# Layer 0 attention with heads along partitions, and probabilities with keys along partitions

### Which function is being tuned?

```python
q = _ln((x @ Wq + bq).reshape(b, s1, H, HD), qn_w, qn_b)
kv = concatenate([y_main @ Wk + bk, y_main @ Wv + bv])      # y_main: the first 496 keys
k, v = _ln(kv[..., :HD], kn_w, kn_b), kv[..., HD:]
kv_dca = (y_dca @ Wkv_dca + bkv_dca)                        # y_dca: the last 16 keys
k_dca, v_dca = _ln(kv_dca[:, :, 0], kn_dca_w, kn_dca_b), kv_dca[:, :, 1]
ctx = softmax(q @ k.T * HD ** -0.5) @ v + softmax(q @ k_dca.T * HD ** -0.5) @ v_dca
return ctx @ Wo + bo                                        # added to x
```

### What does the change do?

The first stage projects with heads along partitions: for each half of the heads (an octet, 8 heads of 16 rows) and 512 tokens or keys, the variance of each head comes from a matmul with a block matrix, then follow a square root, a reciprocal of the whole 128 x 512 chunk and one pass that adds the bias and scales. Queries and keys are kept in float32 in two versions, each with every other head's 16 rows, and in a rounded version. The attention over the last 16 keys is done in this stage, with the heads in blocks of one matrix.

The second stage walks 16 quads (4 heads of one parity, one octet, one batch). Rounded scores serve only for the maximum of 496 keys; the maxima are transposed into rows of the query matrix that the other parity left free, where the key matrix holds minus one, so that the contraction over 32 rows subtracts them. Those scores are computed with keys along partitions, and the exponent is taken straight into the layout that the values need. The values carry a column of ones, which gives the sums; a matmul spreads them, and one reciprocal and one pass divide. The output projection is in the same loop. The diff is cut to its core.

```diff
+    chunks = ([("k", o, b) for o in range(OCTETS) for b in range(BATCH)] + [("l", o, 0) for o in range(OCTETS)]
+              + [("q", o, n) for o in range(OCTETS) for n in range(TOKENS // BANK)])
+    widths = {"k": BANK, "l": BATCH * LAST_KEYS, "q": BANK}
+    groups = P // H0
...
+                for n, w in enumerate(("qn_w", "kn_w", "kn_dca_w", "qn_b", "kn_b", "kn_dca_b")):
+                    sp.dma_start(rows[:, n, :], dram[w].partition_broadcast(P)).then_inc(g_loaded, 16)
+                sp.dma_start(bias[:, 0, :].rearrange("p (o u) -> p o u", u=1), dram["bq"].rearrange("(o p u) -> p o u", p=P, u=1), allow_slow_non_contiguous=True).then_inc(b_loaded, 16)
+                for n, w in ((1, "bkv"), (2, "bkv_last")):
+                    for h in range(groups):
+                        sp.dma_start(bias[h * H0:(h + 1) * H0, n, :].rearrange("p (o u) -> p o u", u=1),
+                                     dram[w].rearrange("(o h a d u) -> h a d o u", h=groups, a=2, d=H0, u=1)[h, 0], allow_slow_non_contiguous=True).then_inc(b_loaded, 16)
...
+                    if kind == "k":
+                        pool.wait_ge(normed_done, c + 1)
+                        pool.tensor_scalar(m.k_round[:, o, place(c)], normed[:, c % 3, :], columns[:, 1:2], columns[:, 4:5],
+                                           ALU.mult, ALU.add).then_inc(round_done, 1)
...
+                def project(c):
+                    kind, o, n = chunks[c]
+                    bank = project_bank[c % 2]
+                    wait_for(pe, normed_done, c - 1)
+                    of = slice(o * P, (o + 1) * P)
+                    if kind == "k":
+                        last = pe.matmul(bank[:], wk_c[:, of], ctx_t[:, place(c)], start=True, stop=True)
+                    elif kind == "l":
+                        last = pe.matmul(bank[:, 0:BATCH * LAST_KEYS], wk_last_c[:, of], last_columns(), start=True, stop=True)
+                    else:
+                        for i in range(DC):
+                            last = pe.matmul(bank[:], wq_c[:, i, of], m.x_t[:, i, place(c)], start=(i == 0), stop=(i == DC - 1))
+                    last.then_inc(projected, 1)
+
+                def variance(c):
+                    width = widths[chunks[c][0]]
+                    pe.wait_ge(squared, c + 1)
+                    wait_for(pe, rooted, c - 1)
+                    pe.matmul(variance_bank[c % 2][:, 0:width], mean[:], squares[:, c % 2, 0:width], start=True,
+                              stop=True).then_inc(variance_ready, 1)
...
+                def scores(t):
+                    b = t * P // QUERIES
+                    wait_for(pe, s_done, t - 1)
+                    for o in range(OCTETS):
+                        for n in range(PARITY):
+                            last = pe.matmul(project_bank[t % 2][:, o * P:(o + 1) * P], m.q0[:, n, o, t * P:(t + 1) * P],
+                                             k_blocks[:, o, b, :], start=(n == 0), stop=(n == PARITY - 1))
+                    last.then_inc(s_ready, 1)
+
+                def turn(t):
+                    pe.wait_ge(share_done, t + 1)
+                    wait_for(pe, turn_kept, t - 1)
+                    for o in range(OCTETS):
+                        last = pe.transpose(variance_bank[t % 2][:, o * P:(o + 1) * P], prob_n[:, t % 2, o * P:(o + 1) * P], m.ident[:])
+                    last.then_inc(turned, 1)
+
+                def out(t):
+                    b = t * P // QUERIES
+                    pe.wait_ge(turn_kept, t + 1)
+                    wait_for(pe, o_kept, t - 1)
+                    for o in range(OCTETS):
+                        last = pe.matmul(value_bank[t % 2][:, o * P:(o + 1) * P], v_blocks[:, b, o, :], prob_t[:, t % 2, o, :],
+                                         start=True, stop=True)
+                    last.then_inc(o_ready, 1)
...
+                def square(c):
+                    kind, o, _ = chunks[c]
+                    act.wait_ge(projected, c + 1)
+                    wait_for(act, variance_ready, c - 1)
+                    act.activation(squares[:, c % 2, 0:widths[kind]], project_bank[c % 2][:, 0:widths[kind]], ACT.Square,
+                                   bias=bias_c[:, kind_of[kind], o:o + 1]).then_inc(squared, 1)
+
+                def take_root(c):
+                    width = widths[chunks[c][0]]
+                    act.wait_ge(variance_ready, c + 1)
+                    wait_for(act, inverse_done, c - 1)
+                    act.activation(root[:, c % 2, 0:width], variance_bank[c % 2][:, 0:width], ACT.Sqrt,
+                                   bias=eps_column[:]).then_inc(rooted, 1)
+
+                def odd(c):
+                    kind, o, _ = chunks[c]
+                    if kind == "l":
+                        return
+                    to = m.q0 if kind == "q" else m.k0
+                    k = kind_of[kind]
+                    act.wait_ge(normed_done, c + 1)
+                    act.activation(to[:, 1, o, place(c)], normed[:, c % 3, :], ACT.Identity, bias=of_parity[:, k, 1, 1:2],
...
+                def normalise(c):
+                    kind, o, _ = chunks[c]
+                    width = widths[kind]
+                    dve.wait_ge(rooted, c + 1)
+                    wait_for(dve, normed_done, c - 1)
+                    dve.reciprocal(inverse[:, c % 2, 0:width], root[:, c % 2, 0:width]).then_inc(inverse_done, 1)
+                    dve.wait_ge(inverse_done, c + 1)
+                    if c >= 3 and chunks[c - 3][0] != "l":
+                        wait_for(dve, odd_done, both_before(c - 2))
+                        wait_for(dve, round_done, both_before(c - 2))
+                        wait_for(dve, even_done, both_before(c - 2))
+                    dve.scalar_tensor_tensor(normed[:, c % 3, 0:width], project_bank[c % 2][:, 0:width], bias_c[:, kind_of[kind], o:o + 1],
+                                             inverse[:, c % 2, 0:width], ALU.add, ALU.mult).then_inc(normed_done, 1)
+
+                def even(c):
+                    kind, o, _ = chunks[c]
+                    k = kind_of[kind]
+                    dve.wait_ge(normed_done, c + 1)
+                    if kind == "l":
+                        dve.tensor_scalar(k_last[:, o, :], normed[:, c % 3, 0:widths[kind]], columns[:, 2:3], columns[:, 5:6], ALU.mult, ALU.add
+                                          ).then_inc(own, 1)
+                        return
+                    to = m.q0 if kind == "q" else m.k0
+                    dve.tensor_scalar(to[:, 0, o, place(c)], normed[:, c % 3, :], of_parity[:, k, 0, 0:1], of_parity[:, k, 1, 0:1],
+                                      ALU.mult, ALU.add).then_inc(even_done, 1)
...
+                def shift(t):
+                    dve.wait_ge(s_ready, t + 1)
+                    s = project_bank[t % 2][:, 0:D].rearrange("p (h k) -> p h k", h=HEADS)
+                    link(dve.tensor_reduce(top[:, t % 2, :], s, AX_X, ALU.max))
+                    wait_for(dve, exp_done, t - 1)
+                    dve.tensor_tensor(shifted[:, t % 2, :].rearrange("p (h k) -> p h k", h=HEADS), s, by_head(top[:, t % 2, :]),
+                                      ALU.subtract).then_inc(s_done, 1)
+
+                def divide(t):
+                    p = prob[:, t % 2, :].rearrange("p (h k) -> p h k", h=HEADS)
+                    dve.wait_ge(exp_done, t + 1)
+                    link(dve.tensor_reduce(total[:, t % 2, :], p, AX_X, ALU.add))
+                    link(dve.reciprocal(share[:, t % 2, :], total[:, t % 2, :]))
+                    wait_for(dve, turned, t - 1)
+                    dve.tensor_tensor(prob_n[:, t % 2, :].rearrange("p (h k) -> p h k", h=HEADS), p, by_head(share[:, t % 2, :]),
+                                      ALU.mult).then_inc(share_done, 1)
...
+                for octet in range(OCTETS):
+                    for h in range(P // H0):
+                        head = octet * (P // H0) + h
+                        sp.dma_start(wo[h * H0:(h + 1) * H0, octet, :], dram["wo"][head // 4, head % 4 * V0:head % 4 * V0 + H0, :]
+                                     ).then_inc(w_loaded, 16)
+                sp.dma_start(bo[:], dram["bo"].partition_broadcast(P)).then_inc(w_loaded, 16)
+                for n, w in enumerate(("bkv", "bkv_last")):
+                    for h in range(P // H0):
+                        sp.dma_start(bv[h * H0:(h + 1) * H0, n, :].rearrange("p (o u) -> p o u", u=1),
+                                     dram[w].rearrange("(o h a d u) -> h a d o u", h=P // H0, a=2, d=H0, u=1)[h, 1], allow_slow_non_contiguous=True).then_inc(b_loaded, 16)
...
+                def score(n, u):
+                    b, octet, par = place(n)
+                    i, q = divmod(u, queries)
+                    rows = slice(i * ROWS, (i + 1) * ROWS)
+                    first = b * QUERIES + q * P
+                    wait_for(pe, top_done, n * units + u - 1)
```

(198 more changed lines are left out.)

589 lines of the change are left out of this document (301 added, 288 removed).

### What does the profiler show before the change?

The page is one execution under the profiler, slowest core; times in us unless marked ns, Lnnn a source line. Parts: engine busy times, 40 slices in busy tenths (PEclk is TensorE's granted clock), DMA queues, the critical chain, the costliest instruction groups (busy, mean ns, idle before and its releaser), DMA issues. The chain is left out here.

```text
span 2403.3 us, 43052 instructions
## 1 busy us (share of the span) xinstructions
PE 2101.8 (87%) x12466; PEld 1742.7 (73%) x12466; DVE 1583.2 (66%) x4455; ACT 1218.2 (51%) x3017; POOL 779.3 (32%) x1123
## 2 busy tenths in 40 slices
PE   5699978598999997859999988888848999996999
PEld 3555546466889996638999977776647999995887
DVE  6687858784777877267777876211146878885665
ACT  3688842174666664026666641332315666662333
POOL 3433322120333331022333217777732333211221
PEclk9777779889999998669999988999988999997999
DMA  2157020101221211000000014888850000004431
GB/s 62 39 113 192 0 88 1 49 17 44 73 71 49 72 66 56 1 24 21 20 15 18 13 44 114 257 242 246 241 175 26 14 20 20 20 1 111 120 108 51
DMA packets 135297, 175.06 MB, mean 73 GB/s; under 512 B 44212, under 2 KB 101540, under 8 KB 132488
## 3 DMA queue, kind: packets, MB, share of 16 engines
q1 hardware_dynamic: 124104, 141.33, 20.3%
q0 software_dynamic: 10656, 29.11, 4.1%
q10 hardware_dynamic: 416, 3.15, 0.3%
HBM read 156.62 MB, written 36.83 MB: 80 GB/s over the span
## 5 line engine op out<-in xcount | busy, mean ns | idle before, releaser
L2311 DVE COPY l2f_x_t<-bank 128x256 f32<-128x256 f32 x111 | 47.2, 425 | 218.6 <-PE bank L2046 216.4
L634 ACT ACTIVATE l1a_prob<-l1a_masked,l1a_shift,l1a_q_scale 128x512 f32<-128x512 f32 x128 | 104.4, 816 | 79.8 <-DVE l1a_shift L688 78.8
L634 ACT ACTIVATE l2a_prob<-l2a_masked,l2a_shift 128x512 f32<-128x512 f32 x128 | 92.7, 725 | 79.9 <-DVE l2a_shift L692 77.2
L634 ACT ACTIVATE l3a_prob<-l3a_masked,l3a_shift 128x512 f32<-128x512 f32 x128 | 92.7, 725 | 79.5 <-DVE l3a_shift L692 76.8
L1173 ACT ACTIVATE l0a_prob<-bank,l0a_shift 128x496 f32<-128x496 f32 (+1 forms) x256 | 122.9, 554 | 2.4 <-DVE l0a_shift L1197 2.3
L2189 POOL DMA_INDIRECT l2f_y_rows<-l2f_y,l2f_target x111 | 110.3, 994 | 33.8 <-issue 23.8
L2184 POOL DMA_INDIRECT l2f_x_rows_of<-l2f_x_rows,l2f_table x111 | 108.0, 973 | 37.2 <-issue 22.9
L2147 ACT COPY l2f_y<-bank 128x256 f32<-128x256 f32 x111 | 41.3, 372 | 154.6 <-DMA l2f_y_rows<-l2f_y,l2f_target 145.3
L2058 PE MATMUL bank<-l2f_x_t,l2f_w 128*128 128x128 f32 x888 | 118.6, 277 | 0.0
L1192 DVE TENSOR_REDUCE l0a_top<-bank 128x1 f32<-128x496 f32 (+1 forms) x256 | 90.3, 412 | 35.1 <-PE bank L1131 34.7
L2058 PEld LDWEIGHTS bank<-l2f_x_t,l2f_w 128*128 128x128 f32 x888 | 109.4, 194 | 0.1
(11 more groups left out here) (563 smaller groups left out, 7568.3 us busy)
## 6 DMA issues: line engine op xcount, KB each, us to landing
l2f_w<-w_rows SPq DMA_DIRECT2D x111, 304.0 KB
l1a_side<-rms SPq DMA_DIRECT2D x16, 1024.0 KB, 4.7
w_rows<-in_l2f_w SPq DMA_DIRECT2D x4, 2048.0 KB
l2f_in_block<-l2f_y_rows SPq DMA_DIRECT2D x8, 768.0 KB, 6.5
l3f_raw<-in_l3f_w SPq DMA_DIRECT2D x24, 256.0 KB, 3.9
l3f_mix<-shares SPq DMA_DIRECT2D x16, 384.0 KB, 3.8
l2f_w_rest<-in_l2f_w SPq DMA_DIRECT2D x111, 48.0 KB
w_rows<-in_l2f_w SPq DMA_DIRECT2D x8, 512.0 KB
```

The lines of the kernel that those rows point to most:

```text
L634: act.activation(prob[:, unit, :], masked[:, unit, :], ACT.Exp, bias=shift[:, unit:unit + 1], scale=q_scale[:, slot, t:t + 1] if qk_norm e ...
L2311: dve.tensor_copy(x_t[:, b % 2, :], turn_bank[b % 2][:, 0:D]).then_inc(x_kept, 1)
```

### How long did it take before?

| | before |
|---|---|
| profiled execution, us | 2405.09 |
| span of the profile, us | 2403.3 |
| TensorE (PE) busy | 2101.8 us, 87% |
| VectorE (DVE) busy | 1583.2 us, 66% |
| ScalarE (ACT) busy | 1218.2 us, 51% |
| GpSimd (POOL) busy | 779.3 us, 32% |
| instructions | 43052 |

### What was expected?

It took VectorE to bound the chunks and TensorE, in step with VectorE, the quads: loop start 150 + 160 + tail 6 gives 316 us, some 22 earlier than 338.35; so 2383 us, range 2342 to 2440.

### What happened to the run time?

The kernel now needs 6.5% more time.

The changed kernel takes 2560.33 us (median of 8 runs, 2551.33 to 2564.82) against 2404.23 us: ratio 1.0646, 95% interval 1.0628 to 1.0663, 156 us slower. In the traces 153 us of it lie in layer 0's attention, which now ends at 491.5 us instead of 338.35.

What follows compares the result with a forecast made beforehand.

Steps and rivals of the forecast that it cites:

- VectorE sets the chunk, 5 us each, 65 us in all.: First stage, twelve full chunks: a reciprocal of about 3.3 us plus other VectorE passes, 5 us a chunk, 65 us in all.
- Some 25 us for the last keys.: After the chunks: the last keys take some 25 us, so the attention stage begins near 117 us instead of 102.
- The start waits for 33 small transfers, the loop begins 33 us after the stage.: Start of attention stage: 33 transfers at 0.39 us issue, 13 us, plus landing and two quads of maxima; loop begins near 150.
- If row tiles overlap in part, a quad takes about 10 us.: Attention loop, 16 quads: with row tiles of 32 partly overlapping, a quad takes about 10 us, in step with VectorE.
- its price of 0.44 us a product: Attention loop: 16 transposed-score products a quad at 0.44 us each, 7 us alone, about 14 with scores and values without overlap.
- the way to the slower side: Attention loop: row tiles run one after another or clock stays low, quad 14 us, near 2446 us; slower given 0.32.

### Why was the prediction wrong?

The forecast was 2383 us, faster, with a range to 2440; the kernel takes 2560.33 us. Against the old kernel, the main cause of the slowdown is that the first stage's chunks run as a chain because of the order in TensorE's queue: with the variance and value products put ahead of the projection that waits, and nothing else changed, the kernel took 2496.26 us, 64 of the 156 us less, and 55 of these 64 were gained ahead of the attention loop. Against the forecast the larger miss is the attention loop at a granted clock near 0.5: it took 264 us, where 166 were forecast. Layer 0's attention ended 175.5 us later than forecast (491.5 against 316): some 75 of them arose in the first stage, 3 in the start of the attention stage and 98 in its loop.

- **"VectorE sets the chunk, 5 us each, 65 us in all."** This step failed. The pieces were right: a reciprocal of 512 columns took 3352 ns against 3.3 us forecast. But a chunk took about 10.0 us, since in program order the variance of the next chunk stands behind a projection that waits for VectorE's last pass on this one, so that VectorE stands idle while TensorE and ScalarE work, and TensorE waits while it works. The forecast put this wait at nothing and gave no reason. Twelve chunks and two short ones took 123 us. In the mended order the chunk took 4.96 us, and all of them 72.7: the estimate was that of a kernel with another queue order. The Trainium skill (TensorE: Matmul & The Clock Gate, Step-by-step: what each phase is for) says that matmuls stay in program order and only weight loads are pulled ahead; the trace agrees, with squares ready at 41.84 us and their product not begun before 49.06.

- **"Some 25 us for the last keys."** This term was too small. They took 40.79 us, 5.3 us a tile, for a like reason: the scores of the next tile are issued behind the transpose of the tile before, which waits for a division that VectorE does only after this tile's maxima, and all this at a clock of 0.54. This was read from the trace and not run on its own. With the chunks it puts the start of the attention stage at 192 us instead of 117.

- **"The start waits for 33 small transfers, the loop begins 33 us after the stage."** Right in size: issuing them took 16.4 us against 13 forecast, VectorE had stood idle for 20.36 us when the last one landed, 17.5 us into the stage, and the loop began 35.75 us after the stage.

- **"If row tiles overlap in part, a quad takes about 10 us."** (A quad is four heads of one batch; the loop walks 16.) This step failed too: the condition held and the price did not. Row tiles of 32 do overlap: the 512 records of the transposed scores, 317 us in sum, took 136.9 us, and 238.8 us when the product between them was made 128 rows high. But a quad took 17.6 us (140.9 us for eight), and 16.89 without an output projection, at a granted clock of 0.5, the 1.2 GHz level. The forecast had taken its price of 0.44 us a product from the old output projection, which ran at a clock of 1.00 (stretch, length, TensorE's busy us and records, granted clock, DMA share, GB/s):

```profile
323.45:337.50 14.05, 14.05 (x64) 1.00 0.00 1
```

The low clock was named in the forecast as the way to the slower side, at 14 us a quad, which was too little. A quad almost wholly at full clock took 11.95 us, of which TensorE waited 1.64 for a maximum, so some 2 us a quad would have been missing there too. By the difference of 4.9 us the low clock costs about 70 us in the 14 quads that have scores; this is an estimate, since no run held the clock at full level throughout. Without it the loop of 264 us would be near 195, under the 236 us that the old loop and output projection took.

- **What keeps the clock low.** Neither of the first two ideas, waits for VectorE and the form of the rounded scores, explains it alone. With the maxima cut to 16 keys TensorE showed no gap for 40 us and the clock stayed at 0.50; with the rounded scores over all 128 rows, or with a whole-array product added per score, it stayed at 0.50 for most of the loop too. What came before it rose is in the rows: an uninterrupted run of value products (32 records in 3.5 to 3.6 us) or of output products (8 records in some 3 to 4 us). The old kernel had such a run of value products every four pairs; the change cuts the same work into bursts of 1.08 us between other products. With the value products put back into one run the clock reached 1.00 after each run, but the kernel took 2569.34 us, because the waits for the maxima grew; with short maxima as well the clock reached 0.73 and the kernel took 2515.03 us. All these runs are of products 112 or 128 rows high; whether the 32 rows of the scores or the break-up into bursts keeps the clock low was not separated. What drops it again within some 3 to 10 us is not settled either: with the whole-array product added it once fell where TensorE shows no idle time at all in the trace, whose ends of products are modelled.

The sum: the attention stage began 90 us later than before (192.05 against 102.40), its start took 36 us where the old loop began within 1 us, and its loop took 264 us against 236 for the old loop and output. 89.7, 35.8 and 27.7 make the 153 us in the traces. The saving was real: over the attention stage ScalarE's busy time fell from 188.9 to 76.8 us and VectorE's from 176.0 to 127.8. It was given back by a chain ahead of the loop and by the clock in it.

### What carries over to other kernels?

Before a pipeline is priced by its busiest engine, write down the order in each in-order queue and ask what ready work stands behind an instruction that waits; a few moved lines were worth 64 us here. Then ask what a finer weave does to TensorE's clock: TensorE busy 29.47 of 30 us at a clock of 0.5 is not a TensorE at its limit. A long run of like products raised the clock here, but it paid only once the waits that it brought were gone too: 2569 us with the long waits; without them 2515, against 2535 for the bursts. Where the clock may halve, look at which level the rows that give the prices were taken, and price both levels from rows at each.

### What did the runs show of the hardware?

- The clock rose after runs of 32-column products as it did after runs of whole-array ones: 32 records in one run of 3.5 to 3.6 us were followed by 1.00 instead of 0.50. The Trainium skill (TensorE: Matmul & The Clock Gate, What's actually happening) gives two levels, 1.2 and 2.4 GHz; the granted clocks of 0.50 and 1.00 agree, with eight value records in 1.08 us at the one and 0.64 at the other.
- A TensorE that the trace shows busy 40 of 40 us can stay at a clock of 0.50 (with the maxima over 16 keys). With a whole-array product added per score, one order of products ran at 0.50 and, for 40 us after a rise, at 1.00: two score units took 8.04 us at the low level (407.16 to 415.20) and 4.37 at the high one (455.12 to 459.49).
- One 128-row product between 32-row products undid most of their overlap, 102 us over the loop: 238.8 us against 136.9 for the same 512 records. The Trainium skill (TensorEngine Tiling (Array Packing), Key Properties) says that a change of tiling mode drains TensorE; the longer time fits that, but no row here shows the drain itself.
- VectorE's reciprocal goes by the column: 343 ns for 32, 1751 for 256, 3352 for 512, about 6.3 ns a column.
